# Attention block with adaptive norm and an int8 product: value splits moved to GpSimd, first products and tail regrouped

**Profiler page.** The page is one execution under the profiler, slowest core; times in us unless marked ns, Lnnn a source line. Parts: engine busy times, 40 slices in busy tenths (PEclk is TensorE's granted clock), DMA queues, the critical chain, the costliest instruction groups (busy, mean ns, idle before and its releaser), DMA issues.

```text
span 126.9 us, 2866 instructions; the slowest of 8 cores (125.6 to 126.9 us)
## 1 busy us (share of the span) xinstructions
PE 113.3 (89%) x822; PEld 76.6 (60%) x822; DVE 96.2 (76%) x198; ACT 78.5 (62%) x133; POOL 46.9 (37%) x62
## 2 busy tenths in 40 slices
PE   5999899978999999989899999999999999887700
PEld 5977677856877865554545454447878778433400
DVE  0249889999899956792758498939999989996850
ACT  4559269993039558654543697990377868997300
POOL 6790030880004001940000002673398974497000
PEclk9999999999999999999999999999999999999997
DMA  2999998995000000000000003999700000024640
GB/s 65 198 297 269 324 336 298 324 247 209 9 0 0 5 0 0 5 0 0 0 5 0 0 8 72 233 151 234 303 10 3 0 5 0 0 83 168 246 172 18
DMA packets 7433, 13.64 MB, mean 107 GB/s; under 512 B 746, under 2 KB 1514, under 8 KB 7412
## 3 DMA queue, kind: packets, MB, share of 16 engines
q1 hardware_dynamic: 7124, 13.00, 35.7%
q10 hardware_dynamic: 288, 0.39, 0.8%
HBM read 11.29 MB, written 2.11 MB: 105 GB/s over the span
## 4 chain that ended last, share of the span: by engine, by line
PE 63%; DVE 8%; issue 8%; DMA 8%; SPq 5%; ACT 2%; DVEq 1%; ACTq 0%
DMA stage<-in_xT 8%; PE bank L203 7%; PE bank L205 7%; PE bank L204 7%; PE bank L979 6%; PE bank L991 5%; PE bank L465 4%; PE bank L934 4%; PE four_banks L957 3%; PE four_banks L203 3%; PE four_banks L204 3%; PE four_banks L205 3%; SPq L558 3%; SPq L211 2%; PE four_banks L921 2%
## 5 line engine op out<-in xcount | busy, mean ns | idle before, releaser
L1510 POOL TENSOR_TENSOR O_lo<-stage,O_hi 128x256 fp32r<-128x256 f32 x16 | 12.3, 793 | 26.9 <-ACT O_hi L1174 26.7
L1157 ACT ACTIVATE pr<-four_banks 128x1024 f32<-128x1024 f32 x12 | 11.6, 1022 | 3.6 <-PE four_banks L966 2.6
L1331 DVE TENSOR_REDUCE mx<-bank 128x4 f32<-128x512 f32 x16 | 10.1, 686 | 4.8 <-PE bank L934 3.4
L1322 DVE TENSOR_REDUCE mx<-four_banks 128x8 f32<-128x1024 f32 x8 | 9.4, 1219 | 0.7 <-PE four_banks L921 0.7
L1165 ACT ACTIVATE stage<-bank 128x512 f32<-128x512 f32 x8 | 4.8, 597 | 8.3 <-PE bank L979 8.3
L229 ACT ACTIVATE WT<-stage 128x512 fp32r<-128x512 f32 x12 | 9.2, 799 | 0.9 <-DMA stage<-in_L_cond_Wq 0.6
L234 DVE TENSOR_TENSOR WT<-stage,WT 128x512 fp32r<-128x512 f32 x8 | 7.7, 964 | 1.6 <-ACT WT L229 1.5
L1355 DVE TENSOR_TENSOR stage<-stage,rdb 128x256 f32<-128x256 f32 x16 | 8.8, 582 | 0.0
L234 POOL TENSOR_TENSOR WT_o<-stage,WT_o 128x512 fp32r<-128x512 f32 x4 | 5.0, 1288 | 10.1 <-ACT WT_o L229 10.1
L229 ACT ACTIVATE xT<-stage 128x512 fp32r<-128x512 f32 x8 | 5.0, 628 | 5.9 <-DMA stage<-in_xT 5.9
L234 DVE TENSOR_TENSOR xT<-stage,xT 128x512 fp32r<-128x512 f32 x7 | 4.8, 690 | 5.0 <-ACT xT L229 5.0
(11 more groups left out here) (179 smaller groups left out, 318.3 us busy)
## 6 DMA issues: line engine op xcount, KB each, us to landing
stage<-in_xT SPq DMA_DIRECT2D x8, 256.0 KB, 8.1
stage<-in_x SPq DMA_DIRECT2D x2, 1024.0 KB, 11.3
out<-stage SPq DMA_DIRECT2D x6, 256.0 KB, 2.7
stage<-in_L_cond_Wq SPq DMA_DIRECT2D x4, 256.0 KB, 6.1
stage<-in_L_cond_Wk SPq DMA_DIRECT2D x4, 256.0 KB, 9.3
stage<-in_L_cond_Wv SPq DMA_DIRECT2D x4, 256.0 KB, 8.8
stage<-in_L_cond_Wo SPq DMA_DIRECT2D x1, 1024.0 KB, 10.8
stage<-in_L_ffn_rhs SPq DMA_DIRECT2D x1, 1024.0 KB, 8.7
```

Source lines behind the costliest of these rows:

```text
L1157: nc.scalar.activation(pr[:, heads, :], four_banks[:, heads, :], ACT.Exp, scale=SCALE).then_inc(a_ex, 1)
L1322: nc.vector.reduce_max(mx[:, :, heads, c].rearrange("p t r -> p r t"), four_banks[:, heads, :].rearrange("p r (t k) -> p r t k", k=P), AX. ...
L1331: nc.vector.reduce_max(mx[:, t, :, c], bank_of("MX", 1, c, t)[:, :].rearrange("p (r k) -> p r k", k=P), AX.X).then_inc(s_mx, 1)
L1510: ns.tensor_tensor(O_lo[:, g, tok], ou(b, g, tok), O_hi[:, g, tok].bitcast(F32), ALU.subtract).then_inc(n_olo, 1)
```

**Timings so far.**

| what | before |
|---|---|
| time, median of 3 runs (range) | 129.24 us (129.16 to 129.81) |
| the profiled execution: its time, its span on the slowest core | 128.49 us, 126.9 us |
| TensorE (PE) matmuls busy | 113.3 us (89%) |
| VectorE (DVE), ScalarE (ACT), GpSimd (POOL) busy | 96.2, 78.5, 46.9 us |
| chain that ended last, by engine | PE 63%, DVE 8%, issue 8%, DMA 8% |
| PE idle ahead of the mask's count (starts 15.89) | 0.42 us |
| PE idle inside the queries of batch 1 (the product that starts at 21.41; VectorE's remainder of the fourth x1 chunk runs 20.62 to 21.30) | 0.43 us |
| last stores issued, end of the span | 122.46 us, 126.9 us |

**Reference program.**

```python
# per batch: H = 16 heads of D = 32
q, k, v = x @ Wq.T, x @ Wk.T, x @ Wv.T            # split into heads
scores = einsum('bhsd,bhtd->bhst', q, k) * D ** -0.5
attn = softmax(where(mask, -inf, scores))         # mask: rows of key validity
out = (attn @ v) merged over heads @ Wo.T
xn = out / rms(out) * rms_scale * (1 + sc) + shift   # sc, shift from silu(cond) @ Wc.T + bc
lhs_scale = max(abs(xn), per row) / 127           # int8 quantization, rounded
rhs_scale = max(abs(rhs), per column) / 127
y = x + (int8(xn) @ int8(rhs)) * lhs_scale * rhs_scale
```

**Patch.** In the setup, GpSimd waits for `gather` (`g_ready` at 3) and then makes all four value remainders; VectorE made the one of chunk 1 before, and GpSimd the others without that wait. TensorE issues the high*high products of the fourth chunk of the first queries ahead of the mask's count instead of behind it. In the tail, six of the eight transposes get fixed banks (0 to 4) and leave the rotation, and their order among the bf16 products changes; the copies of three transposed tiles, (1,1), (1,2), (1,3), go from ScalarE to VectorE, two residual additions, (1,0) and (1,1), from VectorE to GpSimd, the addition (1,2) moves behind the last dequant, and VectorE's scales of the last tile move ahead of `dequant(0, 3)`.

```diff
--- before.py
+++ after.py
@@ -581,9 +581,12 @@
             fill_keys(pool)
             split_lo(pool, nc.gpsimd, "x1", 2)
             split_lo(pool, nc.gpsimd, "wk", 3)
+
+            pool.wait_ge(g_ready, 3)
             split_lo(pool, nc.gpsimd, "wv", 0)
+            split_lo(pool, nc.gpsimd, "wv", 1)
+            split_lo(pool, nc.gpsimd, "wv", 2)
             split_lo(pool, nc.gpsimd, "wv", 3)
-            split_lo(pool, nc.gpsimd, "wv", 2)
 
         def setup_scalar(act):
             act.wait_ge(dve_const, 1)
@@ -692,7 +695,6 @@
             q_low(dve, 0, 1, bank[5])
             select_keys()
             select_sums()
-            split_lo(dve, nc.vector, "wv", 1)
             gather_keys()
             gather_valid()
             keys_low(dve, 0, bank[2])
@@ -705,14 +707,18 @@
             for _ in range(WARM_UP):
                 nc.tensor.matmul(bank[3][:, 0:P], ones_b[:, :], ones_b[:, :], start=True, stop=True)
 
-            def first_queries(k):
-
-                cols = [slice(c * P, (c + 1) * P) for c in range(KC)]
+            cols = [slice(c * P, (c + 1) * P) for c in range(KC)]
+
+            def first_queries_high(k):
+
                 pe.wait_ge(s_hi["x0"], k + 1)
                 pe.wait_ge(s_hi["wq"], k + 1)
                 for c in range(KC):
                     nc.tensor.matmul(bank[4 + c][:, :], hi(WQ, k)[:, cols[c]], x_hi(0, k),
                                      start=(k == 0), stop=False)
+
+            def first_queries_low(k):
+
                 pe.wait_ge(s_lo["x0"][k], 1)
                 for c in range(KC):
                     nc.tensor.matmul(bank[4 + c][:, :], hi(WQ, k)[:, cols[c]], x_lo(0, k), start=False, stop=False)
@@ -732,11 +738,12 @@
                                             start=(s == 0), stop=(s == ST // 2 - 1))
                 last.then_inc(m_cnt, 1)
 
-            first_queries(0)
-            first_queries(1)
-            first_queries(2)
+            for k in range(KC - 1):
+                first_queries_high(k)
+                first_queries_low(k)
+            first_queries_high(KC - 1)
             count_mask()
-            first_queries(3)
+            first_queries_low(KC - 1)
             queries(pe, 1, 0, bank[3])
             keys(pe, 0, bank[2])
             pe.wait_ge(q_lo, n4(0, 1))
@@ -803,11 +810,12 @@
                     ("MX", 1, 3, 3), ("PV", 0, 3), ("RS", 0), ("MT", 1, 1), ("MOD", 0), ("RQ", 2),
                     ("PV", 1, 0), ("RQ", 3), ("PV", 1, 1), ("PV", 1, 2), ("PV", 1, 3), ("WO", 0, 0),
                     ("WO", 0, 1), ("WO", 0, 2), ("WO", 0, 3), ("QTR", 0, 0), ("QTR", 0, 1), ("FF", 0, 0),
-                    ("QTR", 0, 2), ("FF", 0, 1), ("QTR", 0, 3), ("FF", 0, 2), ("QTR", 1, 0), ("FF", 0, 3),
-                    ("QTR", 1, 1), ("FF", 1, 0), ("FF", 1, 1), ("QTR", 1, 2), ("QTR", 1, 3), ("FF", 1, 2)]
+                    ("FF", 0, 1), ("FF", 0, 2), ("FF", 0, 3), ("FF", 1, 0), ("FF", 1, 1), ("FF", 1, 2)]
 
             FIXED = {("Q", 0, 0): 4, ("K", 0): 2, ("Q", 1, 0): 3, ("KB", 0): 1, ("KL", 0): 0, 
-                     ("WO", 1, 0): 0, ("WO", 1, 1): 1, ("WO", 1, 2): 2, ("WO", 1, 3): 3}
+                     ("WO", 1, 0): 0, ("WO", 1, 1): 1, ("WO", 1, 2): 2, ("WO", 1, 3): 3,
+                     ("QTR", 0, 2): 0, ("QTR", 0, 3): 1, ("QTR", 1, 0): 4, ("QTR", 1, 1): 2, ("QTR", 1, 2): 3,
+                     ("QTR", 1, 3): 4}
 
             def bank_of(*item):
                 if item in FIXED:
@@ -1005,6 +1013,10 @@
                     tail_wo(pe, b, t, psum, "wo", ready)
 
                 def transpose_q(b, t):
+                    fixed_after = {(0, 2): (t_xm, n4(1, 0)), (0, 3): (t_xm, n4(1, 1)), (1, 0): (n_rec, B),
+                                   (1, 1): (t_xm, n4(1, 2)), (1, 2): (t_xm, n4(1, 3)), (1, 3): (t_qT, n4(1, 0))}
+                    if (b, t) in fixed_after:
+                        pe.wait_ge(*fixed_after[b, t])
                     tail_q_transpose(pe, b, t, place("QTR", b, t))
 
                 def ffn(b, t):
@@ -1015,7 +1027,7 @@
 
                 def last_ffn(b, t):
 
-                    pe.wait_ge(t_xm, n4(b, 1))
+                    pe.wait_ge(t_qT, n4(0, 3))
                     pe.wait_ge(t_qT, b * ST + t + 1)
                     for i in range(2):
                         half = slice(i * E // 2, (i + 1) * E // 2)
@@ -1099,13 +1111,13 @@
                 transpose_q(0, 2)
                 ffn(0, 1)
                 transpose_q(0, 3)
+                transpose_q(1, 0)
                 ffn(0, 2)
-                transpose_q(1, 0)
                 ffn(0, 3)
+                ffn(1, 0)
                 transpose_q(1, 1)
-                ffn(1, 0)
+                transpose_q(1, 2)
                 ffn(1, 1)
-                transpose_q(1, 2)
                 transpose_q(1, 3)
                 ffn(1, 2)
                 last_ffn(1, 3)
@@ -1277,16 +1289,13 @@
                 tail_quant_act(act, xm, 1, 0)
                 q_copy(0, 2)
                 tail_round(act, xm, 1, 1)
+                q_copy(0, 3)
+                q_copy(1, 0)
+                tail_quant_act(act, xm, 1, 1)
                 tail_round(act, xm, 1, 2)
-                q_copy(0, 3)
                 tail_quant_act(act, xm, 1, 2)
-                tail_quant_act(act, xm, 1, 1)
-                q_copy(1, 0)
-                q_copy(1, 1)
                 tail_round(act, xm, 1, 3)
                 tail_quant_act(act, xm, 1, 3)
-                q_copy(1, 2)
-                q_copy(1, 3)
                 tail_store(act, 1, 2)
                 store_half(act, 1, 3, 1)
 
@@ -1369,10 +1378,15 @@
                         nc.vector.scalar_tensor_tensor(xm[:, b * ST + t, half], bank[i][:, 0:E // 2],
                                                        row_scale[:, col(b, t)], rhs_scale[:, half],
                                                        ALU.mult, ALU.mult).then_inc(t_z, 1)
+                    tail_residual(dve, xm, nc.vector, b, t - 1)
                     for i, half in enumerate(halves):
                         dve.wait_ge(t_z, n4(b, t) + i)
                         res = stage[:, FAST_SLOTS[b], t, half]
                         nc.vector.tensor_tensor(res, xm[:, b * ST + t, half], res, ALU.add).then_inc(t_o[b * ST + t], 1)
+
+                def q_copy(b, t):
+                    dve.wait_ge(t_qT, b * ST + t)
+                    tail_q_copy(dve, nc.vector.tensor_copy, b, t, bank_of("QTR", b, t))
 
                 next_q_low(1, 0)
                 next_q_low(1, 1)
@@ -1490,15 +1504,15 @@
                 tail_norm_shift(dve, xm, gains_of[1], 1, 3)
                 dequant(0, 2)
                 tail_amax(dve, xm, 1, 3)
-                dequant(0, 3)
                 tail_row_scale(dve, 1, 3)
                 tail_row_inv(dve, 1, 3)
+                q_copy(1, 1)
+                dequant(0, 3)
+                q_copy(1, 2)
                 dequant(1, 0)
+                q_copy(1, 3)
                 dequant(1, 1)
-                tail_residual(dve, xm, nc.vector, 1, 0)
-                tail_residual(dve, xm, nc.vector, 1, 1)
                 dequant(1, 2)
-                tail_residual(dve, xm, nc.vector, 1, 2)
                 last_dequant(1, 3)
 
             def gpsimd(pool):
@@ -1544,6 +1558,8 @@
                 tail_residual(pool, xm, nc.gpsimd, 0, 1)
                 tail_residual(pool, xm, nc.gpsimd, 0, 2)
                 tail_residual(pool, xm, nc.gpsimd, 0, 3)
+                tail_residual(pool, xm, nc.gpsimd, 1, 0)
+                tail_residual(pool, xm, nc.gpsimd, 1, 1)
 
             return fs, sync, gpsimd, scalar, vector, tensor
```

**Forecast.** The prediction took the kernel to be bound by TensorE's order of work. From 129.24 us it took 1.3 us for the setup and 0.7 us for the tail, giving 127.2 us, between 126.4 and 128.5.

**After the run.** Faster: a run takes 1.0% less time than it did.

Three executions of the kernel before took 129.16 to 129.81 us (median 129.24), three of the changed kernel 128.15, 128.16 and 128.52 us. The ratio is 0.9897, with a 95% interval of 0.986 to 0.9934: by it the change saves 1.3 us (0.9 to 1.8); the two medians are 1.1 us apart.

What follows compares the result with a forecast made beforehand.

Steps and rivals of the forecast that it cites:

- the setup is worth 1.3 us: Setup: TensorE's 1.28 us idle before the key remainder goes, as VectorE drops a value remainder and GpSimd stays quiet; 1.3 us.
- a microsecond won ahead of the long stretch of matmuls reaches its end: From 29 to about 108 us the waits are nearly all matmuls, so time won before should reach the end.
- The matrix was expected near 25.3 us: Setup: gather matrix ready near 25.3 us, key remainder near 26.9 us, after which TensorE goes on at once.
- the high products ahead of the mask's count bring nothing: Setup: they fill a 0.42 us pause, but TensorE then waits for the fourth x1 chunk's remainder; gain nothing.
- The 0.43 us that the prediction read as TensorE's wait there: Setup: TensorE was said to wait 0.43 us already, before the change, for the fourth x1 chunk's remainder.
- the tail is worth 0.7 us: Tail: last product about 0.9 us earlier, part given back by the addition behind the last dequant and GpSimd's additions; 0.7 us.
- 0.9 was forecast: Tail: the last product should start about 0.9 us earlier, with scales freed and two additions off VectorE, three copies on it.
- The rival of the prediction: Front's gain lost to GpSimd's later splits or scalar copies; VectorE's three copies hold up dequants by 1.3 us; ends at 129.8 us.

**Why the prediction was right in its direction and too large.**

Forecast were 2.0 us less than 129.24, 1.3 for the setup and 0.7 for the tail, so 127.2 us; measured are 1.3 us less by the ratio (0.9897, 0.986 to 0.9934) and a median of 128.16 us.

The main cause of the measured 1.3 us is the setup: VectorE no longer makes a value split, and its two operations for the gather matrix no longer run beside GpSimd's. They fell from 1.37 and 1.12 us to 0.35 and 0.29, and TensorE's pause of 1.28 us ahead of the key remainder went away. With the setup's edits alone, cores granted over 0.975 of the clock started the key remainder 1.26 us earlier, the first bf16 product of the tail 1.14 us earlier, and ended 1.1 to 1.4 us earlier (125.4 and 125.3 us against 126.5 and 126.7 in the two runs that had enough such cores). No run parts the two steps. The split took 1.38 us and the two operations lost 1.85 us together, and each is longer than the pause: by this estimate either step alone might have been enough.

- That the setup is worth 1.3 us, and that a microsecond won ahead of the long stretch of matmuls reaches its end: right within the scatter (1.1 us over all 32 such cores). The matrix was expected near 25.3 us and is ready at 25.2 on one core with the setup's edits alone. Some 0.1 us is given back on the way; by what is not shown. Two costs are seen in the changed kernel: VectorE's 128x2 operation of the conditioning stands 1.0 instead of 0.16 us beside GpSimd's later splits, and on one core the load of `rhs`, issued at 24.8 us, became a wait of 0.5 us.
- That the high products ahead of the mask's count bring nothing, since TensorE then waits for the remainder of the fourth x1 chunk: the traces fit this at the full clock, but no run tries it alone. The pause ahead of the count, 0.4 to 1.5 us on six of the eight cores before, is left on one core of the changed kernel (0.3 us), and seven cores wait 0.8 to 1.4 us for that remainder instead, where x1 also came 1.0 us later. The 0.43 us that the prediction read as TensorE's wait there before is the pause of its weight loads; the products themselves started 0.43 us apart where 0.23 is usual, so about 0.2 us was lost.
- That the tail is worth 0.7 us: too large, and this is the step that failed, by a term that the sum left out. The arithmetic of the tail did better than forecast: the last product starts 0.94 us earlier after the first one (0.9 was forecast), and from the first bf16 product to VectorE's last addition it takes 12.67 us instead of 13.73, 1.06 us less. But the sum ended at the last addition, as if the stretch behind it were constant. It grew by the same 1.06 us, from 4.00 to 5.06 (means of eight cores). GpSimd ends the addition of (1,1) at 120.1 us, where VectorE had both, (1,0) and (1,1), at 118.9, so the store of (1,1) now stands straight ahead of the last three, and the DMA engines, full from 121 to 123.25 us, end their data near 124 us as before. In the mean of the cores that queue is 0.69 us of the 1.06; the rest lies behind the last data and was not isolated. The cause was tried on cores near 0.82 of the clock: with the stores of (1,0) and (1,1) left out of the changed kernel the stretch was 4.2 us instead of 5.0, which is what it is with the tail of before (4.2 to 4.3), while leaving them out of the kernel before changed nothing (ratio 0.9991, 0.9974 to 1.0008).
- How much of the tail's microsecond is left: with the tail part alone the cores over 0.975 ended 0.5 us earlier in the mean (-1.0, -0.6 and -0.1 us in three runs), and the whole change ended 0.2 us ahead of the setup alone on one chip, from six cores. Near 0.82 both ways give 0.45 to 0.5 us. So the best estimates lie between 0.2 and 0.5 us; with this scatter the full-clock spans by themselves do not exclude 0.7.
- The rival of the prediction, that the copies on VectorE hold up its dequants by 1.3 us: not seen. The three copies take 0.41 to 0.43 us each, and the last addition still comes earlier.

**What to carry to other kernels.**

Small VectorE operations that feed TensorE are worth protecting from GpSimd's large ones beside them: making GpSimd wait cost little here, where it had slack, but look at which other VectorE operations then fall under its later work. In a tail, count up to the last byte stored, not to the last addition: an engine with idle time may take work off the critical one, but if it hands over its stores later, they queue in front of the last ones. Compare two traces by stretches and over all cores, since one late load can hide a microsecond.

**What the runs showed of the hardware.**

- Some of VectorE's work on data in SBUF stretches beside GpSimd's 128x512 subtractions by more than its own length: a 128x128 operation from 0.35 to 1.37 us, another from 0.29 to 1.12, a 128x2 one from 0.16 to 1.00. VectorE's subtraction with one operand in PSUM does not: the key remainder took 0.68 us with GpSimd at rest and 0.69 beside it. The Trainium skill, page "SBUF — State Buffer", section "SBUF: two separate sides", says that VectorE and GpSimd share one pair of SBUF ports under an exclusive lock, taken by VectorE's operations with two SBUF inputs (against a GpSimd operation that reads SBUF) or in a two-port mode, and that whichever comes second is blocked until the other's whole instruction is through. The durations here agree: 1.37 us is about one of GpSimd's instructions (1.26 to 1.37 us).
- Where a core was granted 0.82 of the clock in the mean, the setup part brought 0.2 to 0.3 us and not 1.1 to 1.4: with the setup of before, TensorE's pause ahead of the key remainder is 0.8 to 1.5 us on the eight cores at the full clock and does not show on the 30 traced cores near 0.82, where TensorE itself comes later. The worth of such a change is to be compared among cores at one clock.
- Four stores that stand back to back (768 KB on one core) fill the DMA engines at 320 to 390 GB/s, and from the last data to the end of the span pass 1.8 to 3.0 us in the kernel before and 2.2 to 3.0 in the changed one.
